# A graph network kernel: packed edge columns in the build, VectorE's small operations once per loop body, and ScalarE's clear directly behind its own eviction

## What was changed

Three parts. (1) The clamped PSUM column offsets of the edge matmuls, three per batch of eight tiles, are no longer a table of their own (`tile_words`). TensorE's set-up matmul packs the three into one number, low + 128 middle + 16384 high, which goes into the free twelfth word of each quarter row of `words`; in the loop, TensorE unpacks it with six register operations before each batch, and the load of eight registers per half is gone. (2) VectorE makes `hot_b`, `hot_a` and `hot_bv` once per body for 36 steps, instead of once per half for 18, and loads its four base registers after the first `hot_cell` is issued instead of at the start of the body. (3) ScalarE clears bank j right after evicting it, where before it evicted j+1 first. The set-up tables move to match.

```diff
 SPREAD = 32
 COPIES = 4
 EDGE_COLS = 128
+COL_UNIT = 128
 PER = 7
 LO_A, LO_B = 16, 8
 TILES = 4
...
 
         hot_cell = [place(i * 1764, STEPS_IT * CELLS // 2).bitcast(F16).rearrange("p (s c) -> p s c", c=CELLS) for i in range(2)]
         hot_lo = [place(3528 + i * 1152, P * STEPS_IT // 2).bitcast(F16).rearrange("p (l s) -> p l s", s=STEPS_IT) for i in range(2)]
-        hot_a = [place(5832 + i * 144, LO_A * STEPS_IT // 2).bitcast(F16).rearrange("p (l s) -> p l s", s=STEPS_IT) for i in range(2)]
-        hot_b = [place(6120 + i * 72, LO_B * STEPS_IT // 2).bitcast(F16).rearrange("p (l s) -> p l s", s=STEPS_IT) for i in range(2)]
-        hot_bv = [place(6264 + i * 72, LO_B * STEPS_IT // 2).bitcast(F16).rearrange("p (l s) -> p l s", s=STEPS_IT) for i in range(2)]
+        hot_a = place(5832, LO_A * STEPS_ROW // 2).bitcast(F16).rearrange("p (l s) -> p l s", s=STEPS_ROW)
+        hot_b = place(6120, LO_B * STEPS_ROW // 2).bitcast(F16).rearrange("p (l s) -> p l s", s=STEPS_ROW)
+        hot_bv = place(6264, LO_B * STEPS_ROW // 2).bitcast(F16).rearrange("p (l s) -> p l s", s=STEPS_ROW)
         GROUP_HOT = GROUP_TILES * SPREAD + EDGE_COLS - SPREAD
         FIRST_HOT = (GROUP_TILES - 1) * SPREAD
         hot_dst = [place(6408 + i * 2 * GROUP_HOT, 2 * GROUP_HOT).rearrange("p (k c) -> p k c", c=GROUP_HOT) for i in range(2)]
...
         base_col = small[:, 112:112 + TBLK]
         col_raw = small[:, 128:128 + TBLK]
         pair_col = small[:, 432:432 + TBLK]
+        col_pack = edge_t[:, 5256:5256 + P // GROUP_TILES]
         col_c = small[:, 144:144 + TBLK]
         gap = small[:, 160:160 + TBLK + 1]
         step_back = small[:, 176:176 + TBLK]
...
             for b in range(TBLK):
                 mm = pe.matmul(flat[1][64:65, 32 + b * 16:48 + b * 16], base_col[:, b:b + 1], ident[:, ::GROUP_TILES], start=True, stop=True)
             mm.then_inc(S["rows_up"], 1)
-            for c in range(2):
-                pe.wait_ge(S["diff_taken"], c + 1)
-                for j in range(min(8, TBLK - 8 * c)):
-                    mm = pe.matmul(banks[32:33, c, j * 64:(j + 1) * 64], col_c[:, 8 * c + j:8 * c + j + 1], ident[:, ::PAIR], start=True, stop=True)
-                mm.then_inc(S["rows_up"], 1)
+            for b in range(TBLK):
+                mm = pe.matmul(flat[1][0:1, 256 + b * 16:272 + b * 16], col_c[:, b:b + 1], col_pack, start=True, stop=True)
+            mm.then_inc(S["rows_up"], 1)
 
             pe.wait_ge(S["need_ready"], 1)
             for j in range(PER):
...
                 pe.sem_inc(S["group_done"], 4)
                 first_regs = [registers(pe, QUART, f"first{u}_") for u in range(2)]
                 last_regs = [registers(pe, QUART, f"last{u}_") for u in range(2)]
-                tile_regs = [registers(pe, TILES_IT // PAIR, f"tile{u}_") for u in range(2)]
+                col_regs = [[registers(pe, 4, f"col{u}_{k}_") for k in range(2)] for u in range(2)]
                 pe.wait_ge(S["words_taken"], WORDS)
                 with pe.Fori(0, ITERS // 2) as it:
                     row = words[:, bass.ds(it, 1), :].rearrange("p a k -> p (a k)")
-                    tiles = tile_words[:, bass.ds(it, 1), :].rearrange("p a k -> p (a k)")
                     for u in range(2):
                         i = it * 2 + u
 
...
                                 pe.lower_val(a * 4 + PSUM_BASE)
                             return at
 
-                        def edges(k):
+                        def edges(k, packed):
                             bank = 2 * u + k
-                            col = [0] + [pe.snap(g, donate=True, min_val=0, max_val=EDGE_COLS - SPREAD) for g in tile_regs[u][4 * k + 1:4 * k + 4]]
+                            low, middle, high, rest = col_regs[u][k]
+                            pe.reg_alu(rest, packed, COL_UNIT, ALU.python_divide)
+                            pe.reg_alu(low, rest, -COL_UNIT, ALU.mult)
+                            pe.reg_alu(low, low, packed, ALU.add)
+                            pe.reg_alu(high, rest, COL_UNIT, ALU.python_divide)
+                            pe.reg_alu(middle, high, -COL_UNIT, ALU.mult)
+                            pe.reg_alu(middle, middle, rest, ALU.add)
+                            col = [0] + [pe.snap(g, donate=True, min_val=0, max_val=EDGE_COLS - SPREAD) for g in (low, middle, high)]
                             for c in col[1:]:
                                 pe.lower_val((c + bank * 512) * 4 + (PSUM_BASE + BANKS * 2048) if bank else c * 4 + (PSUM_BASE + BANKS * 2048))
                             pe.wait_ge(batch_landed[bank], it * 16 + 16)
...
                         at = slots(first_regs[u][0:HALF])
                         pe.wait_ge(S["hot_ready"], i + 1)
                         steps(0, at, first_regs[u][HALF:HALF + 2])
-                        pe.load(tile_regs[u], tiles[:, u * 8:u * 8 + 8])
-                        edges(0)
+                        edges(0, first_regs[u][QUART - 1])
                         pe.load(last_regs[u], row[:, 2 * QUART * u + QUART:2 * QUART * (u + 1)])
                         at = slots(last_regs[u][0:HALF])
                         steps(1, at, last_regs[u][HALF:HALF + 2])
-                        edges(1)
+                        edges(1, last_regs[u][QUART - 1])
 
             def rounds():
                 pe.sem_inc(R["summed"], 4)
...
                 act.activation(to[:, :, GROUP_TILES - 1], at[:, :, 0], ACT.Copy).then_inc(S["diff_taken"], 1)
             act.wait_ge(S["rows_up"], 1)
             act.activation(bases[:, 4:4 + NGROUP], flat[1][64:65, 32:32 + NGROUP], ACT.Copy).then_inc(S["words_taken"], 1)
-            for c in range(2):
-                act.wait_ge(S["rows_up"], c + 2)
-                n = min(512, NTILE // PAIR - c * 512)
-                act.activation(tile_words.rearrange("p a k -> p (a k)")[:, c * 512:c * 512 + n], banks[32:33, c, 0:n], ACT.Copy).then_inc(S["words_taken"], 1)
+            quarts = words.rearrange("p a (q k) -> p a q k", k=QUART)
+            act.wait_ge(S["rows_up"], 2)
+            act.activation(quarts[:, :, :, QUART - 1], flat[1][0:1, 256:256 + NGROUP].rearrange("p (a q) -> p a q", q=4), ACT.Copy).then_inc(S["words_taken"], 1)
             act.wait_ge(S["stats_ready"], 1)
             act.activation(std[:, :], mean_var[:, :, 1], ACT.Sqrt, bias=eps).then_inc(S["std_ready"], 1)
-            act.wait_ge(S["rows_up"], 4)
+            act.wait_ge(S["rows_up"], 3)
             act.activation(ends_row, flat[1][96:97, 0:NDUO], ACT.Copy).then_inc(S["words_taken"], 1)
             steps = banks[0:1, :, :].rearrange("p a c -> p (a c)")[:, 0:NSTEP].rearrange("p (a s) -> p a s", s=STEPS_ROW)
-            quarts = words.rearrange("p a (q k) -> p a q k", k=QUART)
             nines = steps.rearrange("p a (q k) -> p a q k", k=HALF)
             act.wait_ge(S["step_row_up"], 1)
             act.activation(quarts[:, :, :, 0:HALF], nines, ACT.Copy).then_inc(S["words_taken"], 1)
-            act.wait_ge(S["words_taken"], 5)
+            act.wait_ge(S["words_taken"], 4)
             act.sem_inc(S["step_row_taken"], 1)
             act.wait_ge(S["step_row_up"], 2)
             act.activation(quarts[:, :, :, HALF:HALF + 2], nines[:, :, :, PARTS[0][1] - 1::PARTS[1][1] - PARTS[0][1]], ACT.Copy).then_inc(S["words_taken"], 1)
-            act.wait_ge(S["words_taken"], 6)
+            act.wait_ge(S["words_taken"], 5)
             act.sem_inc(S["words_taken"], 1)
             act.sem_inc(S["step_row_taken"], 1)
             act.wait_ge(S["norm_ready"], 1)
...
                         act.activation(stage_duo[s][:, :, j * WIN:(j + 1) * WIN].rearrange("p h (w d) -> p h w d", w=DUO),
                                        duo[j % BANKS].rearrange("p w (d h) -> p h w d", h=BLOCKS), ACT.Copy,
                                        accum_out=row_sum[:, qsl]).then_inc(S["evacuated"], 1)
-                        if j > 0:
-                            clear(j - 1)
-                    clear(DPB - 1)
+                        clear(j)
                 for s in range(2):
                     evacuate(s, s, 0)
                 with act.Fori(1, DENSE // 2) as it:
...
             dve.tensor_tensor(keys, shifted, src_rows_i, ALU.bitwise_or).then_inc(S["keys_ready"], 1)
             for b in range(TBLK):
                 dve.tensor_scalar(cmp16[:, b, :], iota2k[:, 0:MARKS], markw[:, b:b + 1], None, ALU.is_gt).then_inc(S["cmp_ready"], 1)
+            link(dve.tensor_scalar(col_pack, ident[:, 3 * PAIR::GROUP_TILES], float(COL_UNIT), None, ALU.mult))
+            link(dve.tensor_tensor(col_pack, col_pack, ident[:, 2 * PAIR::GROUP_TILES], ALU.add))
+            link(dve.tensor_scalar(col_pack, col_pack, float(COL_UNIT), None, ALU.mult))
+            dve.tensor_tensor(col_pack, col_pack, ident[:, PAIR::GROUP_TILES], ALU.add)
             dve.tensor_scalar(sel8, iota8, kcol[:, 0:1], None, ALU.is_equal)
             dve.tensor_scalar(sel2, iota2, kcol[:, 0:1], None, ALU.is_equal)
```

(45 more changed lines are left out.)

## What the kernel has to compute

```python
h = relu(layernorm(x))
agg_src  = segment_sum(h[src], dst, 6250)
agg_edge = segment_sum(edge_attr, dst, 6250)        # edge_attr: 200000 x 128
x = x + relu(concat([h, agg_src, agg_edge], 1) @ W.T + b)
h = relu(layernorm(x))
for W_l, b_l, W_r in two_layers:                    # mean over incoming edges
    h = relu(segment_sum(h[src], dst, 6250) / deg[:, None] @ W_l + b_l + h @ W_r)
out = x + h
```

## Where the time went without the edit

| | |
|---|---|
| median of three runs | 1580.8 us (1579.15 to 1582.48) |
| the profiled execution's own time | 1577.42 us |
| its span | 1575.7 us |
| mean granted TensorE clock | 0.965 |
| TensorE matmul busy | 1411.5 us (90%) |
| VectorE / ScalarE / GpSimd busy | 836.2 / 463.2 / 656.8 us |

### One profiled run, no edit

How to read it: one execution, slowest core, us unless ns; L and a number is a source line. 1 busy time by engine, 2 the same in 40 slices (tenths; PEclk the granted TensorE clock), 3 DMA queues, 4 the chain that set the end, 5 groups by cost and what they waited for, 6 DMA issues and landing times.

```text
span 1575.7 us, 36820 instructions
## 1 busy us (share of the span) xinstructions
PE 1411.5 (90%) x12165; PEld 1257.7 (80%) x12166; DVE 836.2 (53%) x2017; ACT 463.2 (29%) x1425; POOL 656.8 (42%) x767
## 2 busy tenths in 40 slices
PE   5574999999999898898999999899999989999866
PEld 5462999998998888887888877688888868888755
DVE  4856888888888787773355554432222222222111
ACT  0281012345567666663223322211111110000000
POOL 2321000001111111113637777534777755577772
PEclk9796999999999999999999999999999999999988
DMA  5004677878888887886535554555565565566562
GB/s 156 18 22 127 186 206 215 227 226 237 239 246 243 243 246 232 245 243 216 196 105 193 197 179 144 157 192 163 197 204 194 190 175 182 191 222 212 176 173 63
DMA packets 284676, 294.53 MB, mean 187 GB/s; under 512 B 19413, under 2 KB 250016, under 8 KB 284624
## 3 DMA queue, kind: packets, MB, share of 16 engines
q1 hardware_dynamic: 235541, 213.75, 43.1%
q0 software_dynamic: 26016, 69.24, 15.8%
q10 hardware_dynamic: 23067, 10.89, 2.4%
HBM read 245.70 MB, written 48.11 MB: 186 GB/s over the span
## 4 chain that ended last, share of the span: by engine, by line
PE 52%; POOL 24%; issue 11%; ACT 3%; DMA 2%; DVE 1%; ACTq 0%; DVEq 0%; POOLq 0%
POOL shared L820 24%; PE edge_banks L998 19%; PE edge_banks L1035 15%; PE banks L979 10%; PE edge_banks L994 4%; DMA shared<-g_rows,list_src 2%; PE edge_banks L1066 1%; ACT own L1173 1%; PE banks L1053 1%; ACT shared L1210 1%; ACT g_even L1170 0%; PE banks L927 0%; ACT edge_t L1163 0%; POOL edge_t L793 0%; ACT banks L1205 0%
## 5 line engine op out<-in xcount | busy, mean ns | idle before, releaser
L820 POOL DMA_INDIRECT shared<-g_rows,list_src x555 | 541.4, 975 | 275.3 <-issue 170.7
L1035 PE MATMUL edge_banks<-g_even,shared 128*128 128x257 f16 (+1 forms) x3822 | 448.9, 275 | 5.4 <-DMA shared<-counts 4.5
L1035 PEld LDWEIGHTS edge_banks<-g_even,shared 128*128 128x128 fp8e3 x3822 | 374.9, 98 | 65.9 <-issue 4.7
L998 PE MATMUL edge_banks<-shared 128*128 128x128 f32 x2744 | 339.9, 276 | 0.0
L998 PEld LDWEIGHTS edge_banks<-shared 128*128 128x128 f32 x2744 | 323.7, 193 | 0.0
L800 POOL DMA_DIRECT2D counts<-shared x156 | 76.4, 490 | 506.1 <-ACT shared L1210 477.2
L1210 ACT ACTIVATE shared<-banks 128x392 uint16<-128x392 f32 x312 | 153.9, 494 | 292.8 <-PE banks L979 287.1
L1577 DVE SCALAR_TENSOR_TENSOR shared<-edge_banks,shared,own 128x128 f32<-128x128 f32 x98 | 34.4, 351 | 385.6 <-PE edge_banks L1035 336.2
L1035 PE MATMUL edge_banks<-shared 128*128 128x256 f16 x1911 | 226.0, 272 | 0.9 <-DVE own L1559 0.9
L1509 DVE TENSOR_TENSOR shared<-iota,shared 128x3528 f16<-128x3528 f16 x98 | 195.6, 1996 | 47.5 <-PE banks L979 47.2
L1035 PEld LDWEIGHTS edge_banks<-shared 128*128 128x128 fp8e3 x1911 | 185.5, 97 | 31.5 <-DVE own L1559 1.2
(11 more groups left out here) (269 smaller groups left out, 1069.4 us busy)
## 6 DMA issues: line engine op xcount, KB each, us to landing
shared<-in_edge_attr SPq DMA_DIRECT2D x195, 512.0 KB, 4.2
shared<-counts SPq DMA_DIRECT2D x117, 784.0 KB
counts<-shared POOLq DMA_DIRECT2D x156, 196.0 KB, 3.5
shared<-g_rows,list_src POOLq DMA_INDIRECT x555
shared<-hot_rows SPq DMA_DIRECT2D x20, 304.0 KB, 3.7
g_rows<-g_even SPq DMA_DIRECT2D x1, 3136.0 KB, 15.6
g_rows<-shared ACTq DMA_DIRECT2D x49, 64.0 KB
g_rows<-g_even ACTq DMA_DIRECT2D x49, 64.0 KB
```

Of the source, the lines that this page charges most:

```text
L820: pool.indirect_dma_start(ring_g[k % 2][:, t, 0:2 * D], None, g_rows[r], bass.IndirectOffsetOnAxis(ap=list_src[:, at + t:at + t + 1], axis ...
L998: mm = pe.matmul(edge_wide[bank][:, :, at], ring[:, bank * GROUP_TILES + j, :], hot_dst[u][:, k, (j - 1) * SPREAD:j * SPREAD].unsqueeze(1) ...
L1035: mm = pe.matmul(acc[s][:, 0:wide], stream8[slot][:, order[h], :], G[r % 2][:, order[h], 0:wide], start=h == 0, stop=h == BLOCKS - 1, skip ...
```

## Forecast, written ahead of the run

The prediction took TensorE to bound the build. From 1580.8 us it took 17 us for the hole before the first edge batch and 3 us for ScalarE's clear, giving 1561; it forecast 1562 us, 8 in 10 between 1543 and 1586.

## Measured

Run time went down by 2.9%.

The changed kernel takes 1534.3 us (median of four runs, 1532.9 to 1538.8) beside 1580.1 us before: ratio 0.971, 95% interval 0.969 to 0.974.

The account below looks back on a forecast made before the run.

Parts of the forecast that it names:

- Where the change acts: Build stage, 185 to 735 us into the span: TensorE bounds it, losing mostly one hole before each half body's first edge batch.
- The size of the hole: TensorE before the first edge batch: 0.20 us idle in each of 98 half bodies, 20 us; with longer holes 29.1 us.
- The price of unpacking: TensorE's sequencer, before both edge batches: six register operations guessed mostly hidden, leaving about a third of the hole.
- The rival, 1598 us: TensorE's sequencer: slow divisions keep the first hole and open another before the second batch, +20 us less 3; slower 0.18.
- ScalarE's earlier clear: Late build: it removes most of TensorE's wait for cleared banks, 4.5 us in 200 us; counted as 3 us gained.
- VectorE's part: Build: VectorE saves issue time and fixed cost of small operations, but TensorE scarcely waits for it: 0 us.
- The sum: Whole kernel: 1580.8 less 17 us for the hole and 3 us for ScalarE's clear, 1561 us; predicted as 1562 us.
- 17 us for the columns: TensorE before the first edge batch: gain from removing the eight-register load, with about a third of the hole left.

## Review

### Why the prediction had the right way and less than half the size

**The main cause.** The kernel went from 1580.1 to 1534.3 us, where 1562 were forecast. Before, TensorE's sequencer, which hands the engine its instructions, loaded eight registers (0.60 us) between nine short step matmuls and the first edge batch, 98 times, and in 74 of them TensorE sat idle behind it, 46.2 us in all. The packed columns remove that load, and the idle time with it (1.9 us are left). With that part alone the kernel took 1543.7 us; with an eight-register load put at the old place in the otherwise changed kernel (eight of twelve registers loaded early) it took 1591.8 us, beside 1540.3 us without. That is above the kernel before, for the unpacking (0.23 us) then stands beside the load: the idle time at this place is 68.8 us, 22.6 us more than before, 0.23 us for each of 98 half bodies. These three kernels also clamp the numbers that ScalarE and TensorE wait against, with one register operation each; clamping costs the changed kernel 4 to 6 us.

**Where the change acts: right.** The prediction named TensorE as the limit of the build and the register load's hole as the main loss. The build took 44.6 us less in the profiled executions and the set-up 1.8 us more, 42.8 us less in the span. The build began at 151 us and not at 185 as the prediction says, but no term of its sum rests on that.

**The size of the hole: the step that failed first.** The prediction took TensorE's idle time before the first edge batch as 0.20 us each and 29.1 us in all, from the matmul rows. The weight loads of the same line show 0.38 us in one such place and 46.2 us in all, and they were right: their idle time at that line fell by 44.3 us and the build by 44.6. The Trainium skill, "Perfetto Trace Analysis", section Identifying the Most-Contended Engine, says that matmul busy time is not a good measure of how close a kernel is to its roofline, because the instructions are pipelined, and points to the busy share of the weight loads, among others. Here, from 300 to 500 us, the number of matmuls rose by 7% (1722 to 1848); their busy time rose by 4% (189.3 to 196.2 us), that of the weight loads by 7% (180.0 to 192.4 us).

**The price of unpacking: the guess that failed second.** The prediction let about a third of the hole stay for the six register operations that unpack the columns. (With a third of 29.1 us left, 19 us are gained and not the 17 of its sum.) The six operations take 0.23 us before each batch and are hidden: 1.9 us of the 46.2 are left. The rival, 1598 us by a second hole before the other batch, did not come. It was not far: with 0.146 us more of register operations per batch the kernel took 23.5 us longer.

**ScalarE's earlier clear: 3 us forecast, by a way that failed.** The prediction had the earlier clear of a PSUM bank take away most of TensorE's wait for cleared banks. That wait did not shrink: TensorE's matmuls wait 6.6 us for the clears after, 5.1 before. With the old order put back the kernel took 1546.5 us instead of 1540.3 (1538.7 when run again), all three with the clamps; the intervals of the first two ratios to the kernel before touch at 0.976. A few microseconds are likely and not proved, and from where is open.

**VectorE's part: 0 us forecast, 0 us measured.** With VectorE's small operations once per body and nothing else but the clamps the kernel took 1579.7 us beside 1580.1, and on top of the packed columns 1546.5 instead of 1543.7. They only moved VectorE's idle time: in the first case it waited 76.6 us for TensorE between 150 and 690 us, instead of 43.0.

**The sum.** 17 us for the columns were 36.5 us measured alone. The forecast range ended at 1543 us, too high by 9 us, since it was laid around the small hole. The rest up to 46 us can be ScalarE's order and the absence of the clamps, neither measured sharper than a few microseconds.

### What to carry to other kernels

When the array starves for instructions, read the hole in the weight-load rows, not in the matmul rows, and look up the sequencer's own instructions on the lines between: their durations stand in the trace though no busy time counts them. A register load costs by its place: behind an edge batch, whose weight loads fill some 1.8 us, a load of 0.85 us was mostly hidden (13.3 us of idle time put down to no engine at 196 such places), and behind nine steps, which fill 0.8 us, one of 0.60 us left 0.47 us of idle time on average, so pack numbers into words that are loaded anyway. An experiment that adds work must use its result, or the program that runs may not have it: count instructions first.

### What the runs showed of the hardware

- A register load out of SBUF on a sequencer took 0.34 us for four registers, 0.59 us for eight and 0.85 us for twelve: some 64 ns for each register and 85 ns besides.
- Six register operations with two divisions ran as one fused record of 0.23 us, much less than a load of eight registers.
- How much of the sequencer's work behind nine steps is hidden, taken as that work less the idle time of the weight loads and without address computations, came out at 0.13 us on average before (0.60 less 0.47) and at 0.12 us with the eight-register load put back beside the unpacking (0.82 less 0.70). It differs from place to place: 0.22 us in the hole of 0.38 us, and with part of the unpacking doubled all of 0.376 us is hidden before most batches and some 0.05 us in the 51 holes.
- The clamps, a record of 0.04 us for each nine steps on TensorE's sequencer and eight operations per block on ScalarE's, went with 4 to 6 us more in the changed kernel (1540.3 and 1538.7 beside 1534.3 us). Beside the old hole none of that showed (1579.7 us with VectorE's part and the clamps).
